# Splitting VectorE's far product in a graph scan, with GpSimd's adds in a new order

## The chip, the cores and the metric

The kernel runs on one core of one Trainium2 chip. The metric is the time of one execution in device microseconds (us). Engines are called as the profile calls them: PE is TensorE, DVE is VectorE, ACT is ScalarE, POOL is GpSimd, SP is SyncE.

## What is computed

Four graph layers follow each other, each with a residual and a layer norm: a gated graph network, five grouped graph convolutions, a graph attention, and a gated scan over the 128 nodes of 64 graphs. The change touches the scan alone:

```python
def step(h, i):
    x = jnp.take(h_e, i, axis=1)
    row = jnp.take(norm_adjT, i, axis=1)
    x_par = jnp.einsum('bj,bjd->bd', row, h)
    iou = x @ W_ioux.T + b_ioux + x_par @ W_iouh.T + b_iouh
    r, z = jnp.split(iou, 2, axis=1)
    r, z = (jax.nn.sigmoid(r), jax.nn.sigmoid(z))
    hc = jnp.tanh(x @ W_coux.T + b_coux + x_par * r @ W_couh.T + b_couh)
    h_new = z * x_par + (1.0 - z) * hc
    h = jax.lax.dynamic_update_slice(h, h_new[:, None, :], (0, i, 0))
    return (h, None)
h_out, _ = jax.lax.scan(step, h_e, jnp.arange(n))
```

Node i needs x_par, a sum over the new states of all nodes before it and the old states of those behind it, weighted by the normalized edges.

## The kernel before

The first three layers take some 750 us and are not touched. The scan (`gated_scan`) goes through the 128 nodes in 4 spans of 32 nodes, each of 4 blocks of 8. A tile of the scan is 128 features x 64 graphs, so one node is 64 columns and k nodes are k x 64. At the start of a span, matmuls give the sums over all nodes outside of it (`sums`, which the trace shows as `hn`, since it lies in that buffer). Within a span, the state of node n is added to the sums of later nodes in three ways:

- The next node, n+1, by a short chain on VectorE. x_par(n+1) = z x_par(n) coef + (1 - z) hc coef + sums(n+1). The first product by the coefficient is made by GpSimd from x_par(n) (line 1728, the "near product"), multiplied by z on VectorE (line 1821) and added to sums(n+1) as `early` (line 1837). near_z, (1 - z) coef, is line 1838, `late` = near_z hc is line 1770 behind the tanh, and `early` + `late` = x_near (line 1775), the x_par of the next node.
- The nodes n+2 and on, up to ten behind the block's first (in a span's last block only to its end): the new state (line 1780, shown as `hn`) times the coefficients, in one VectorE instruction, the "far product" (line 1786, `far`, two buffers by the parity of n). `FARS[n]` is its number of nodes: 9, 8, ... 2 over the 8 nodes of a block; 6, 5, ... 0 in the last block of a span. GpSimd adds it to `sums` in two instructions: the nearest of these nodes, n+2, by itself (line 1737, `near_added`), since `early` of the next step reads it, and then the rest (line 1744, `far_added`).
- Nodes further on by matmuls of whole blocks, added as a "correction" on VectorE (line 1833) ahead of `early` in five of the 32 steps: s=2 of three blocks and s=7 of two.

Here n = 8p + s is the node of a span, p its block and s its place in the block. Each engine runs its own list in the order in which the code is written, with semaphores between the engines. VectorE's order in a step n is: `late`, `fresh`, x_near, the state and the far product of node n-1 (all in `after_tanh`), then xr = r x_par (1817), the z products (1821), a correction if there is one, `early` (1837) and near_z (1838). The sigmoid of r comes from ScalarE (1692), the tanh too (1698). GpSimd's order is: the near product of n, the nearest's add of node n-1, the rest's add of node n-1, then in 12 of 32 steps the building of a matrix for the corrections (`step_mat`, 1711), and in the last block of three spans the cutting of edges for the next span (150). In between, TensorE runs the gates, corrections, and matmuls that only keep it busy (`keep_busy`, 1916). SP loads the coefficients of the block after the next (`load_coefs`) once a block's far products are made.

`alone(pool, ...)` is a wait that is always met; it takes the place of a second wait on one instruction.

Of the kernel before, what the change touches and what calls it, by code (L numbers as in the profile page):

```python
# [15 lines left out]
ALU = mybir.AluOpType  # L16
# [3 lines left out]
P = 128  # L20
B = 64
# [4 lines left out]
S = 8  # L26
# [140 lines left out]
def alone(eng, met):  # L167


    eng.wait_ge(met, 1)  # L170
# [1353 lines left out]
def gated_scan(nc, dram, X, adj, keep, space, x_fm, consts, ahead, near_coefs, x_kept, kept, out):  # L1524

    with ExitStack() as ctx:
# [3 lines left out]
        def sem(name):  # L1530
            return ctx.enter_context(nc.semaphore(name))
# [8 lines left out]
        sums = space[:, 0:16].rearrange("p b d -> p (b d)").rearrange("p (i b) -> p i b", b=B)  # L1540
# [3 lines left out]
        h_new = space[:, 56:64].rearrange("p b d -> p (b d)").rearrange("p (k n b) -> p k n b", k=2, b=B)  # L1544
# [11 lines left out]
        far = sb("far", [P, 2, REACH - 1, B])  # L1556
# [30 lines left out]
        near_x_ready, near_z_ready, zx_ready = sem("near_x_ready"), sem("near_z_ready"), sem("zx_ready")  # L1587
        corr_added, early_ready, late_ready = sem("corr_added"), sem("early_ready"), sem("late_ready")
        fresh_ready = sem("fresh_ready")
        far_ready, near_added, far_added = sem("far_ready"), sem("near_added"), sem("far_added")  # L1590
        h_ready = sem("h3_ready")
        h_turned, h_nm_ready, rows_in = sem("h_turned"), sem("h_nm_ready"), sem("rows_in")
        kept_in, stored = sem("kept_in"), sem("stored")
# [12 lines left out]
        def coef(n, count_from, count):  # L1606

            p, s = divmod(n, S)
            return coefs[:, p % 2, FIRST_OF[s] + count_from:FIRST_OF[s] + count_from + count]

        FARS = [last_target(n) - n - 1 for n in range(SPAN)]
# [5 lines left out]
        def corrections_before(span, p, s):  # L1617

            return span * len(CORRECTIONS) + sum(at < (p, s) for at in CORRECTIONS)
# [3 lines left out]
        @block_of_engines.sync  # L1623
        def _(sp):
            sp.sem_inc(rows_in, 16)

            def by_node(rows):

                return rows.rearrange("n (b g) d -> n b (g d)", g=NG)

            def load_kept(span):
                for p in range(BLOCKS):
                    block = span * BLOCKS + p
                    sp.dma_start(result[:, p].rearrange("p g d -> p (g d)"),
                                 by_node(x_kept[block * S:(block + 1) * S])).then_inc(kept_in, 16)

            def store(span):
                for p in range(BLOCKS):
                    block = span * BLOCKS + p
                    sp.dma_start(by_node(out[block * S:(block + 1) * S]),  # L1640
                                 result[:, p].rearrange("p g d -> p (g d)")).then_inc(stored, 16)
                sp.wait_ge(stored, (span + 1) * BLOCKS * 16)

            sp.wait_ge(kept, 16 * 8)
            load_kept(0)
            for span in range(P // SPAN):
                for p in range(BLOCKS):
                    block = span * BLOCKS + p

                    sp.wait_ge(h_nm_ready, 2 * (block + 1))  # L1650
                    sp.wait_ge(base_done, (span + 1) * NG)
                    sp.dma_start(by_node(X[block * S:(block + 1) * S]),
                                 h_nm[:, p].rearrange("p g d -> p (g d)")).then_inc(rows_in, 16)
                    if p == 0 and span + 1 < P // SPAN:
                        sp.wait_ge(sums_ready, span + 1)
                        load_inverse(sp, dram, inverse_fm, span + 1, inverse_in)
                    if p == BLOCKS - 1:

                        sp.wait_ge(rows_in, 16 * (block + 2))
                    if block + 2 < P // S:  # L1660

                        sp.wait_ge(far_ready, span * FAR_NODES + min(S * (p + 1), FAR_NODES))
                        load_coefs(sp, near_coefs, coefs, block + 2, coefs_in)
                sp.wait_ge(normed, span + 1)
                store(span)
                if span + 1 < P // SPAN:
                    load_kept(span + 1)
# [36 lines left out]
        @block_of_engines.gpsimd  # L1704
        def _(pool):
            def build(span, pair, half):

                groups = slice(2 * half, 2 * half + 2)
                alone(pool, consts["identity_in"])
                pool.wait_ge(pair_done, span * len(BLOCK_PAIRS) + pair + 1)  # L1710
                nc.gpsimd.tensor_tensor(
                    step_mat[:, pair % 2, groups],
                    between[:, bass.ds(span, 1), pair, groups].squeeze(1).unsqueeze(2).broadcast_to([P, 2, GB, S]),
                    same_graph[:].unsqueeze(1).broadcast_to([P, 2, GB, S]), ALU.mult).then_inc(step_ready, 1)


            when = {(0, 2): 0, (0, 5): 1, (1, 3): 2, (1, 7): 3, (2, 3): 4, (2, 6): 5}
            builds = {p * S + s + half: (pair, half) for (p, s), pair in when.items() for half in range(2)}
            for span in range(0, P // SPAN):
                for n in range(SPAN):  # L1720
                    p, s = divmod(n, S)
                    turn = span * SPAN + n + 1
                    if n + 1 < SPAN:
                        if s == 0:
                            pool.wait_ge(coefs_in[p % 2], (span * (BLOCKS // 2) + p // 2 + 1) * 16 * S)
                        alone(pool, consts["identity_in"])
                        pool.wait_ge(x_ready, turn)
                        nc.gpsimd.tensor_tensor(x_near[:, n % 2, 0], x_par(n), coef(n, 0, 1).squeeze(1),  # L1728
                                                ALU.mult).then_inc(near_x_ready, 1)
                    if n and FARS[n - 1] > 0:  # L1730

                        if n > 1:
                            alone(pool, consts["identity_in"])
                            pool.wait_ge(far_added, span * REST_NODES + min(n - 1, REST_NODES))
                        alone(pool, consts["identity_in"])
                        pool.wait_ge(far_ready, span * FAR_NODES + n)
                        nc.gpsimd.tensor_tensor(sums[:, n + 1], sums[:, n + 1], far[:, (n - 1) % 2, 0], ALU.add).then_inc(near_added, 1)  # L1737
                    if n and FARS[n - 1] > 1:

                        rows, count = slice(n + 2, n + 1 + FARS[n - 1]), FARS[n - 1]  # L1740
                        if (p, s) in CORRECTIONS:
                            alone(pool, consts["identity_in"])
                            pool.wait_ge(corr_added, corrections_before(span, p, s) + 1)
                        nc.gpsimd.tensor_tensor(sums[:, rows], sums[:, rows], far[:, (n - 1) % 2, 1:count], ALU.add).then_inc(far_added, 1)  # L1744
                    if n in builds:
                        build(span, *builds[n])
                    if p == BLOCKS - 1 and span + 1 < P // SPAN:
                        cut_edges(nc, adj_span, adj, keep, span + 1, s, span_cut)

                for p in range(BLOCKS):  # L1750
                    block = span * BLOCKS + p
                    pool.wait_ge(moments_ready, block + 1)
                    nc.gpsimd.tensor_tensor(mv[:, p, :, 1], mv[:, p, :, 1], consts["eps"][:, 0:NG],
                                            ALU.add).then_inc(var_eps, 1)
                    pool.wait_ge(var_eps, block + 1)
                    nc.gpsimd.tensor_tensor(rstd[:, p], mv[:, p, :, 1], consts["minus_half"][:, 0:NG],  # L1756
                                            ALU.pow).then_inc(rstd_ready, 1)

        @block_of_engines.vector
        def _(dve):  # L1760
            nc.vector.tensor_tensor(bias[:], bias_x[:], bias_h[:], ALU.add).then_inc(bias_ready, 1)

            def after_tanh(span, n):
# [17 lines left out]
                if FARS[n] > 0:  # L1781
                    if n > 1:

                        dve.wait_ge(far_added, span * REST_NODES + n - 1)
                    dve.wait_ge(h_ready, turn)
                    nc.vector.tensor_tensor(far[:, n % 2, 0:FARS[n]], coef(n, 1, FARS[n]),  # L1786
                                            h_new[:, p % 2, s].unsqueeze(1).broadcast_to([P, FARS[n], B]),
                                            ALU.mult).then_inc(far_ready, 1)

            dve.sem_inc(added, 1)  # L1790
            for span in range(0, P // SPAN):
# [16 lines left out]
                for n in range(SPAN):  # L1808
# [10 lines left out]
                    if n + 1 < SPAN:  # L1819
# [6 lines left out]
                        if (p, s) in CORRECTIONS:  # L1826
# [11 lines left out]
                        nc.vector.scalar_tensor_tensor(out=near_z, in0=gate_column(Z, n), scalar=1.0,  # L1838
                                                       in1=coef(n, 0, 1).squeeze(1), op0=ALU.subtract, op1=ALU.mult,
                                                       reverse0=True).then_inc(near_z_ready, 1)  # L1840
                        dve.wait_ge(early_ready, step)
                    else:
                        dve.wait_ge(h_ready, turn - 1)
# [320 lines left out]
```

## Time and profile before

| | |
|---|---|
| median of 3 runs | 1162.51 us (1157.18 to 1176.58) |
| the profiled execution | 1156.73 us, span 1154.9 us |
| VectorE busy | 860.3 us (74% of the span) |
| TensorE matmul busy | 967.5 us (84%) |
| GpSimd busy | 546.0 us (47%) |
| ScalarE busy | 483.3 us (42%) |

The span is the time from the first to the last instruction on the core. A row of the timeline has the start in us from the beginning of the span, the duration, the engine, the line, the operation and its tiles; what stands in brackets is the time in which the engine sat idle before it, and who ended that. Instructions of VectorE overlap at their ends, so the distance of two starts can be less than the duration of the first. The busy shares are means over four very different layers; the scan is read from its own stretches.

### The profile page before, as it was taken

The numbers are of one execution on the slowest core, as the hardware profiler recorded it, in microseconds if no ns is written. First come the engines' busy times: TensorE is split into PE (matmuls) and PEld (weight loads), VectorE is DVE, ScalarE is ACT, GpSimd is POOL, SyncE is SP. The second block draws the span as 40 slices with busy tenths as digits, with TensorE's granted clock in tenths as the row PEclk, the third lists the DMA queues.
The fourth block names the chain that finished last, engine by engine and source line by source line (L and its number), as shares of the span: only waits on it lengthen the run. The fifth ranks groups of instructions, "written<-read, shape, count | busy, mean of one in ns | idle before, by whom it ended". The sixth has DMA issues, their size and how long they took to land. (4 is left out here: it accounts for less than half of the span.)

```text
span 1154.9 us, 22478 instructions
## 1 busy us (share of the span) xinstructions
PE 967.5 (84%) x7517; PEld 632.6 (55%) x7517; DVE 860.3 (74%) x2855; ACT 483.3 (42%) x1130; POOL 546.0 (47%) x809
## 2 busy tenths in 40 slices
PE   8999999999999999995958982577777767776873
PEld 4565656555566565653747862455444544544551
DVE  3567777877677787777356999578878887878886
ACT  3444444444444444443316767633313322331331
POOL 2233534334343444433016756646736655664662
PEclk9999999999999999997989995589979999999997
DMA  5012110202011110200003004505444352734331
GB/s 166 3 40 61 40 38 20 75 10 74 20 40 48 38 41 17 60 15 8 16 20 61 3 14 163 214 2 130 115 142 107 70 124 90 155 89 142 70 79 47
DMA packets 74533, 77.07 MB, mean 67 GB/s; under 512 B 30705, under 2 KB 52529, under 8 KB 73905
## 3 DMA queue, kind: packets, MB, share of 16 engines
q1 hardware_dynamic: 73553, 75.14, 24.3%
q8 instruction: 59, 0.97, 0.4%
q14 instruction: 57, 0.47, 0.2%
q10 hardware_dynamic: 864, 0.49, 0.2%
HBM read 60.03 MB, written 11.38 MB: 62 GB/s over the span
## 5 line engine op out<-in xcount | busy, mean ns | idle before, releaser
L456 POOL TENSOR_TENSOR zh<-z,h 128x512 f32<-128x512 f32 x64 | 96.7, 1511 | 218.2 <-ACT z L391 218.2
L595 DVE TENSOR_TENSOR n<-n,z 128x512 f32<-128x512 f32 x80 | 71.7, 897 | 51.5 <-ACT n L401 51.2
L585 DVE SCALAR_TENSOR_TENSOR n_pre<-ps,b_hh,r 128x512 f32<-128x512 f32 x80 | 59.6, 745 | 65.4 <-ACT r L389 65.4
L389 ACT ACTIVATE r<-ps,b_rz 128x512 f32<-128x512 f32 x80 | 55.0, 687 | 118.5 <-PE ps L731 118.4
L1692 ACT ACTIVATE ps<-ps,bias 128x64 f32<-128x64 f32 x128 | 37.2, 290 | 146.4 <-PE ps L1889 146.4
L1744 POOL TENSOR_TENSOR hn<-hn,far 128x256 f32<-128x256 f32 (+7 forms) x116 | 87.8, 757 | 12.5 <-DVE hn L1833 12.5
L391 ACT ACTIVATE z<-ps,b_rz 128x512 f32<-128x512 f32 x80 | 55.0, 687 | 82.3 <-PE ps L735 82.3
L1889 PE MATMUL ps<-x_near,wh 128*32 128x64 f32 x2048 | 56.4, 229 | 36.3 <-DVE x_near L1775 31.7
L731 PE MATMUL ps<-agg_sb,w_both 128*128 128x512 f32 x160 | 83.0, 600 | 0.0
L686 PEld LDWEIGHTS ps<-h,w_hh 128*128 128x128 f32 x256 | 48.6, 190 | 61.2 <-issue 61.2
L735 PE MATMUL ps<-agg_sb,w_both 128*128 128x512 f32 x160 | 81.7, 592 | 0.0
L733 PE MATMUL ps<-agg_sb,w_both 128*128 128x512 f32 x160 | 81.7, 592 | 0.0
L1889 PEld LDWEIGHTS ps<-x_near,wh 128*32 128x32 f32 x2048 | 35.3, 111 | 79.9 <-DVE x_near L1775 76.1
L1728 POOL TENSOR_TENSOR x_near<-x_near,coefs 128x64 f32<-128x64 f32 x124 | 45.0, 363 | 69.0 <-DVE x_near L1775 37.4
L1786 DVE TENSOR_TENSOR far<-coefs,hn 128x576 f32<-128x576 f32 (+6 forms) x120 | 67.4, 561 | 13.3 <-DVE hn L1780 1.8
L387 ACT COPY agg_sb<-ps 128x512 f32<-128x512 f32 x80 | 46.9, 586 | 71.5 <-PE ps L719 71.5
L686 PE MATMUL ps<-h,w_hh 128*128 128x256 f32 x256 | 76.1, 379 | 0.0
L1916 PE MATMUL ps<-x_fm,identity 128*128 128x64 f32 (+3 forms) x232 | 75.1, 406 | 0.0
L1889 PE MATMUL ps<-xr,wh 128*32 128x64 f32 x1024 | 41.5, 234 | 39.4 <-DVE xr L1817 33.7
L1698 ACT ACTIVATE hc<-ps,bias 128x64 f32<-128x64 f32 x128 | 40.1, 313 | 72.4 <-PE ps L1889 72.4
L719 PEld LDWEIGHTS ps<-edges,h_rows 128*128 128x128 f32 x512 | 66.7, 191 | 3.8
L719 PE MATMUL ps<-edges,h_rows 128*128 128x128 f32 x512 | 67.5, 275 | 0.0
(223 smaller groups left out, 2415.3 us busy)
## 6 DMA issues: line engine op xcount, KB each, us to landing
coefs<-near_coefs SPq DMA_DIRECT2D x16, 320.0 KB, 6.8
coefs<-near_coefs SPq DMA_DIRECT2D x16, 288.0 KB, 7.1
h_in<-in_x_fm SPq DMA_DIRECT2D x16, 256.0 KB, 3.8
x_rows<-in_x_nm SPq DMA_DIRECT2D x16, 256.0 KB, 3.9
adj<-in_adj_nm SPq DMA_DIRECT2D x16, 256.0 KB, 3.0
X<-in_x_nm SPq DMA_DIRECT2D x8, 512.0 KB, 4.1
inverse_fm<-inverse_by_node SPq DMA_DIRECT2D x4, 1024.0 KB, 9.2
coefs<-near_coefs SPq DMA_DIRECT2D x16, 256.0 KB, 7.1
```

The source lines that it names most:

```text
L456: nc.gpsimd.tensor_tensor(zh[:, s, :], z[:, s, :], src[:, s, :], ALU.mult).then_inc(zh_ready, 1)
L585: nc.vector.scalar_tensor_tensor(out=n_pre[:, s, :], in0=ps[:, HN[s], :], scalar=b_hh[:, 2:3], in1=r[:, s, :], op0=ALU.add, op1=ALU.mult). ...
L595: nc.vector.tensor_tensor(n[:, s, :], n[:, s, :], z1[:, s, :], ALU.mult).then_inc(n_scaled, 1)
L686: nc.tensor.matmul(ps[:, HN[s], cols], w_hh[:, 2, :], state[:, s, cols], start=True, stop=True)
L719: one = nc.tensor.matmul(ps[:, SHARED[1 - s], g * P:(g + 1) * P], rows[:, s, g * P:(g + 1) * P], edges[:, s, g * P:(g + 1) * P], start=Tru ...
L731: nc.tensor.matmul(ps[:, R[s], :], w_both[:, layer, 0, :], agg_sb[:, s, :], start=False, stop=True).then_inc(r_done, 1)
L733: nc.tensor.matmul(ps[:, SHARED[s], :], w_both[:, layer, 2, :], agg_sb[:, s, :], start=True, stop=True).then_inc(n_done, 1)
L735: nc.tensor.matmul(ps[:, Z[s], :], w_both[:, layer, 1, :], agg_sb[:, s, :], start=False, stop=True).then_inc(z_done, 1)
L1744: nc.gpsimd.tensor_tensor(sums[:, rows], sums[:, rows], far[:, (n - 1) % 2, 1:count], ALU.add).then_inc(far_added, 1)
L1786: nc.vector.tensor_tensor(far[:, n % 2, 0:FARS[n]], coef(n, 1, FARS[n]), h_new[:, p % 2, s].unsqueeze(1).broadcast_to([P, FARS[n], B]), AL ...
L1889: one = nc.tensor.matmul(ps[rows, bank, column], wh[:, which, rows], moving, start=False, stop=True, skip_group_check=True)
L1916: nc.tensor.matmul(ps[:, TURN, 0:nodes * B], identity[:], x_fm[:, 0:nodes, :], start=True, stop=True, skip_group_check=True)
```

## The change

The far product is made in two instructions. The nearest node's part (64 columns, `first_ready`) stays where the whole product was, behind the new state. The other nodes' part (`spread_far`, `far_ready`) is issued one step later, behind near_z and ahead of `late`. On GpSimd the add of the rest of node n-2 stands in step n, behind the near product of n and ahead of the nearest's add of node n-1; before, the rest's add of node n-1 stood behind the nearest's add of n-1. The nearest's add waits for the rest's add ahead of it to complete, as the two can touch the same rows of `sums`. The wait for a correction moves with the add.

```diff
@@ sync
-                        sp.wait_ge(far_ready, span * FAR_NODES + min(S * (p + 1), FAR_NODES))
+                        sp.wait_ge(first_ready, span * FAR_NODES + min(S * (p + 1), FAR_NODES))
+                        sp.wait_ge(far_ready, span * REST_NODES + min(S * (p + 1), REST_NODES))
@@ gpsimd
+                    if n > 1 and FARS[n - 2] > 1:
+
+                        rows, count = slice(n + 1, n + FARS[n - 2]), FARS[n - 2]
+                        if divmod(n - 1, S) in CORRECTIONS:
+                            alone(pool, consts["identity_in"])
+                            pool.wait_ge(corr_added, corrections_before(span, *divmod(n - 1, S)) + 1)
+                        alone(pool, consts["identity_in"])
+                        pool.wait_ge(far_ready, span * REST_NODES + n - 1)
+                        nc.gpsimd.tensor_tensor(sums[:, rows], sums[:, rows], far[:, n % 2, 1:count], ALU.add).then_inc(far_added, 1)
                     if n and FARS[n - 1] > 0:
 
                         if n > 1:
                             alone(pool, consts["identity_in"])
                             pool.wait_ge(far_added, span * REST_NODES + min(n - 1, REST_NODES))
                         alone(pool, consts["identity_in"])
-                        pool.wait_ge(far_ready, span * FAR_NODES + n)
+                        pool.wait_ge(first_ready, span * FAR_NODES + n)
                         nc.gpsimd.tensor_tensor(sums[:, n + 1], sums[:, n + 1], far[:, (n - 1) % 2, 0], ALU.add).then_inc(near_added, 1)
-                    if n and FARS[n - 1] > 1:
-
-                        rows, count = slice(n + 2, n + 1 + FARS[n - 1]), FARS[n - 1]
-                        if (p, s) in CORRECTIONS:
-                            alone(pool, consts["identity_in"])
-                            pool.wait_ge(corr_added, corrections_before(span, p, s) + 1)
-                        nc.gpsimd.tensor_tensor(sums[:, rows], sums[:, rows], far[:, (n - 1) % 2, 1:count], ALU.add).then_inc(far_added, 1)
@@ vector, after_tanh
-                        dve.wait_ge(far_added, span * REST_NODES + n - 1)
+                        dve.wait_ge(far_added, span * REST_NODES + min(n - 1, REST_NODES))
+                        dve.wait_ge(near_added, span * FAR_NODES + n - 1)
                     dve.wait_ge(h_ready, turn)
-                    nc.vector.tensor_tensor(far[:, n % 2, 0:FARS[n]], coef(n, 1, FARS[n]),
-                                            h_new[:, p % 2, s].unsqueeze(1).broadcast_to([P, FARS[n], B]),
-                                            ALU.mult).then_inc(far_ready, 1)
+                    nc.vector.tensor_tensor(far[:, n % 2, 0], coef(n, 1, 1).squeeze(1), h_new[:, p % 2, s],
+                                            ALU.mult).then_inc(first_ready, 1)
+
+            def spread_far(span, n):
+
+                p, s = divmod(n, S)
+                nc.vector.tensor_tensor(far[:, n % 2, 1:FARS[n]], coef(n, 2, FARS[n] - 1),
+                                        h_new[:, p % 2, s].unsqueeze(1).broadcast_to([P, FARS[n] - 1, B]),
+                                        ALU.mult).then_inc(far_ready, 1)
@@ vector, the step, behind near_z
+                        if n and FARS[n - 1] > 1:
+                            dve.wait_ge(h_ready, turn - 1)
+                            spread_far(span, n - 1)
                         dve.wait_ge(early_ready, step)
```

On GpSimd, in the first block of a span, steps n=2 and n=3 before. Line 1728 is the near product, 1737 the nearest's add, 1744 the rest's add, 1711 step_mat:

```order
L1728 TENSOR_TENSOR x_near<-x_near,coefs 128x64
L1737 TENSOR_TENSOR hn<-hn,far 128x64
L1744 TENSOR_TENSOR hn<-hn,far 128x448
L1711 TENSOR_TENSOR step_mat<-between,same_graph 128x256
L1728 TENSOR_TENSOR x_near<-x_near,coefs 128x64
L1737 TENSOR_TENSOR hn<-hn,far 128x64
L1744 TENSOR_TENSOR hn<-hn,far 128x384
```

The same steps on GpSimd in the change. Line 1729 is the near product, 1739 the rest's add, 1747 the nearest's add, 1712 step_mat:

```order
L1729 TENSOR_TENSOR x_near<-x_near,coefs 128x64
L1739 TENSOR_TENSOR hn<-hn,far 128x512
L1747 TENSOR_TENSOR hn<-hn,far 128x64
L1712 TENSOR_TENSOR step_mat<-between,same_graph 128x256
L1729 TENSOR_TENSOR x_near<-x_near,coefs 128x64
L1739 TENSOR_TENSOR hn<-hn,far 128x448
L1747 TENSOR_TENSOR hn<-hn,far 128x64
```

The rest's add has moved from behind the nearest's add to ahead of it, and is that of one node earlier (512 columns where 448 stood).

On VectorE, at the same place (step n=1, up to the x_near of n=2), before. Line 1780 is the state, 1786 the far product, 1817 xr, 1821 the z products, 1837 `early`, 1838 near_z, 1770 `late`, 1771 `fresh`, 1775 x_near:

```order
L1780 TENSOR_TENSOR hn<-fresh,ps 128x64
L1786 TENSOR_TENSOR far<-coefs,hn 128x576
L1817 TENSOR_TENSOR xr<-x_near,ps 128x64
L1821 TENSOR_TENSOR ps<-x_near,ps 128x128
L1837 TENSOR_TENSOR early<-hn,ps 128x64
L1838 SCALAR_TENSOR_TENSOR ps<-ps,coefs 128x64
L1770 TENSOR_TENSOR ps<-ps,hc 128x64
L1771 SCALAR_TENSOR_TENSOR fresh<-ps,hc 128x64
L1775 TENSOR_TENSOR x_near<-early,ps 128x64
```

The same place on VectorE in the change. Line 1783 is the state, 1790 the first part of the product, 1796 its rest, 1827 xr, 1831 the z products, 1847 `early`, 1848 near_z, 1773 `late`, 1774 `fresh`, 1778 x_near:

```order
L1783 TENSOR_TENSOR hn<-fresh,ps 128x64
L1790 TENSOR_TENSOR far<-coefs,hn 128x64
L1827 TENSOR_TENSOR xr<-x_near,ps 128x64
L1831 TENSOR_TENSOR ps<-x_near,ps 128x128
L1847 TENSOR_TENSOR early<-hn,ps 128x64
L1848 SCALAR_TENSOR_TENSOR ps<-ps,coefs 128x64
L1796 TENSOR_TENSOR far<-coefs,hn 128x512
L1773 TENSOR_TENSOR ps<-ps,hc 128x64
L1774 SCALAR_TENSOR_TENSOR fresh<-ps,hc 128x64
L1778 TENSOR_TENSOR x_near<-early,ps 128x64
```

512 of the 576 columns have moved from ahead of xr to ahead of `late`.

## Rows read from the trace of the kernel before

**Rows 1.** Windows by L1775: stretch, length; VectorE busy (count), granted clock, DMA share, GB/s

```profile
758.79:836.23 77.44, 6.48 (x30) 0.96 0.37 92
858.76:936.70 77.94, 6.48 (x30) 0.96 0.42 105
958.92:1035.54 76.62, 6.49 (x30) 1.00 0.46 107
1057.76:1134.42 76.66, 6.49 (x30) 0.98 0.33 71
```

**Rows 2.** Timeline, one step with a short product, fourth span: start, duration, engine, line

```profile
1127.37 0.22 DVE L1775 TENSOR_TENSOR x_near<-early,ps 128x64 f32<-128x64 f32 x1
...
1127.73 0.32 POOL L1728 TENSOR_TENSOR x_near<-x_near,coefs 128x64 f32<-128x64 f32 x1 [0.71 <-DVE x_near L1775]
1127.88 0.38 DVE L1786 TENSOR_TENSOR far<-coefs,hn 128x192 f32<-128x192 f32 x1
...
1128.95 0.22 DVE L1837 TENSOR_TENSOR early<-hn,ps 128x64 f32<-128x64 f32 x1
...
1129.09 0.23 DVE L1838 SCALAR_TENSOR_TENSOR ps<-ps,coefs 128x64 f32<-128x64 f32 x1
1129.45 0.23 DVE L1770 TENSOR_TENSOR ps<-ps,hc 128x64 f32<-128x64 f32 x1
...
1129.72 0.22 DVE L1775 TENSOR_TENSOR x_near<-early,ps 128x64 f32<-128x64 f32 x1
```

**Rows 3.** Timeline, one step with the longest product, first span, second block

```profile
780.07 0.22 DVE L1775 TENSOR_TENSOR x_near<-early,ps 128x64 f32<-128x64 f32 x1
...
780.61 0.76 DVE L1786 TENSOR_TENSOR far<-coefs,hn 128x576 f32<-128x576 f32 x1
...
781.29 0.21 DVE L1817 TENSOR_TENSOR xr<-x_near,ps 128x64 f32<-128x64 f32 x1
...
781.54 0.32 POOL L1737 TENSOR_TENSOR hn<-hn,far 128x64 f32<-128x64 f32 x1 [0.79 <-DVE far L1786]
...
781.82 1.27 POOL L1744 TENSOR_TENSOR hn<-hn,far 128x512 f32<-128x512 f32 x1
781.89 0.22 DVE L1837 TENSOR_TENSOR early<-hn,ps 128x64 f32<-128x64 f32 x1 [0.19 <-POOL hn L1737]
```

**Rows 4.** Timeline of GpSimd behind the first span: an operation and one that depends on it

```profile
845.26 0.20 POOL L1753 TENSOR_TENSOR mv<-mv,eps 128x4 f32<-128x4 f32 x1 [8.75 <-DVE mv L1860]
845.54 1.01 POOL L1756 TENSOR_TENSOR rstd<-mv,minus_half 128x4 f32<-128x4 f32 x1
```

**Rows 5.** Groups by form, GpSimd: count, busy us, mean ns, idle before it

```profile
L1744 POOL TENSOR_TENSOR hn<-hn,far 128x512 f32<-128x512 f32 x12 | 15.2, 1266 | 0.0
...
L1744 POOL TENSOR_TENSOR hn<-hn,far 128x64 f32<-128x64 f32 x16 | 5.1, 319 | 0.0
```

**Rows 6.** Groups by form, VectorE: the far product and the corrections

```profile
L1786 DVE TENSOR_TENSOR far<-coefs,hn 128x512 f32<-128x512 f32 x12 | 9.1, 759 | 1.0
L1786 DVE TENSOR_TENSOR far<-coefs,hn 128x320 f32<-128x320 f32 x16 | 9.1, 568 | 1.8 <-DVE hn L1780 0.2
...
L1833 DVE TENSOR_TENSOR hn<-hn,ps 128x320 f32<-128x320 f32 x12 | 5.8, 487 | 1.7 <-POOL hn L1737 1.7
...
L1833 DVE TENSOR_TENSOR hn<-hn,ps 128x192 f32<-128x192 f32 x8 | 2.8, 354 | 0.0
...
L1786 DVE TENSOR_TENSOR far<-coefs,hn 128x64 f32<-128x64 f32 x4 | 1.0, 248 | 0.4
```

**Rows 7.** Timeline: a far product and GpSimd's near product at the same time

```profile
788.75 0.74 DVE L1786 TENSOR_TENSOR far<-coefs,hn 128x384 f32<-128x384 f32 x1
...
789.03 0.63 POOL L1728 TENSOR_TENSOR x_near<-x_near,coefs 128x64 f32<-128x64 f32 x1
```

**Rows 8.** Windows, fourth span: PE, PEld, DVE, ACT, POOL busy, then granted clock

```profile
1080.00:1084.00 4.00, 2.94 (x51) 2.24 (x54) 3.36 (x15) 0.87 (x4) 2.62 (x5) 1.00 0.93 118
1084.00:1088.00 4.00, 3.39 (x57) 2.15 (x49) 3.27 (x13) 1.30 (x5) 3.35 (x8) 0.80 1.02 196
```

More of the change, by code:

```diff
@@ L1589, in gated_scan @@
         fresh_ready = sem("fresh_ready")
-        far_ready, near_added, far_added = sem("far_ready"), sem("near_added"), sem("far_added")
+        first_ready, far_ready, near_added, far_added = sem("first_ready"), sem("far_ready"), sem("near_added"), sem("far_added")
         h_ready = sem("h3_ready")
```

## The prediction

> **What bounds the kernel now.** The change lies in the scan alone, so I first cut the scan out of the trace. A window view of the write of x_near (L1775), from the first to the last of each span of 32 nodes, gives four stretches of 77.44, 77.94, 76.62 and 76.66 us, 30 steps each, 308.66 us together [rows 1]: 2.57 us for a step. The reader should see that this is a recurrence: 120 steps in a row, in which nothing counts but the time from one x_near to the next.
>
> Then I read the timeline of a step with a short far product [rows 2], with X for the start of x_near. It lasts 1129.72 - 1127.37 = 2.35 us. GpSimd's near product starts at X + 0.36, VectorE's far product at X + 0.51, `early` at X + 1.58. From `early` to the next instruction, near_z, it is 0.14, from near_z to `late` 0.36 (`late` waits for near_z's own completion), from `late` to the next x_near 0.27. This 2.35 is the floor: the steps with small products all have it, and nothing in the change shortens that chain.
>
> A step with a long far product [rows 3] shows what lengthens it. The product of 576 columns starts at 780.61, and xr can start only 0.68 later, 0.08 less than the product's own 0.76 (I use 0.07). GpSimd's add of the nearest node waits for the whole product, starts at 781.54, and `early` starts 0.35 after that. The long add (512 columns, 1.27 us) comes behind, and nobody waits for it: before the next step's near product it is done. So before, a step costs 2.35 plus what of the far product doesn't fit, and GpSimd's long add is free. All that can be won is 308.66 less 120 floors and the corrections: see the second rival.
>
> **The change part by part.** VectorE's product is cut in two: 64 columns stay behind the state, and the rest (k x 64 columns) goes behind near_z of the next step. It covers the same elements with one more instruction in 116 steps. GpSimd does the same adds, but the order in its queue is new: near product of node n, then the rest of node n-2, then the nearest of n-1. The nearest's add waits for the rest's add to complete. `early` still waits for the nearest's add. That puts the long add, formerly free, into the recurrence.
>
> GpSimd's new chain, from rows: near product at X + 0.36; the next add 0.28 later (two adds behind each other: 781.54 to 781.82, [rows 3]); the rest's add takes P; then the wait for its own completion. GpSimd waiting for itself is shown in [rows 4]: an operation of 0.20 us, the dependent one 0.28 after its start, so 0.08 over its length. The nearest's add to `early` is 0.35. So `early` can't start before X + 0.36 + 0.28 + P + 0.08 + 0.35 = X + 1.07 + P. P runs in a straight line from 0.32 us for 64 columns to 1.27 for 512 [rows 5]: 0.45, 0.59, 0.72, 0.86, 1.00 and 1.13 between. Against the 1.58 of today it is late from P = 0.51 on, that is, from 192 columns.
>
> VectorE's new chain: `early` to near_z 0.14, near_z to the rest's product another 0.14 (nothing to wait for), to `late` its duration D less 0.07, `late` to x_near 0.27: 0.48 + D in place of 0.77. D from [rows 6], straight lines between: 0.25, 0.33, 0.41, 0.49, 0.57, 0.63, 0.70, 0.76 us for 64 to 512 columns. The 0.13 us of waiting for near_z covers only the smallest.
>
> A step is then the longest of 2.35, 1.58 + 0.48 + D = 2.06 + D, and 1.07 + P + 0.48 + D = 1.55 + P + D. In step s of a block (n = 8p + s), P belongs to node n-2 and D to node n-1, in all blocks of a span but the last: s=2: P 512 and D 448 columns, 1.55 + 1.27 + 0.70 = 3.52; s=3: 3.31; s=4: 3.12; s=5: 2.90; s=6: 2.68; s=7: 2.47; s=0: 2.35 (the sum is under the floor); s=1: 2.06 + 0.76 = 2.82. The corrections (L1833) stand between the nearest's add and `early` before and after, and lengthen a step by their 0.487 or 0.354 us [rows 6] and 0.04 for their completion: 0.53 at s=2 of three blocks, 0.39 at s=7 of two. Block 0, s=1 to 7: 20.82. Blocks 1 and 2: 2.35 + 20.82 + 0.92 = 24.09 each. In the last block the products are smaller (5, 4, 3, 2 and 1 nodes): 2.35, 2.63, 3.43, 2.68, 2.47, 2.35, 2.35, together 18.26. A span: 87.26; four: 349.0. Against 308.66 that is **+40.4 us**. This is the main term.
>
> Collision of the two engines. The first product (X + 0.51 to 0.76) will run while the rest's add starts (X + 0.64). [rows 7] has the nearest case: GpSimd's near product, begun at 789.03 while VectorE's product ran to 789.49, took 0.63 instead of 0.32, so about two thirds of the 0.46 us of overlap were lost. Two thirds of 0.12 are 0.08 us, in the 21 steps a span that GpSimd sets: 84 x 0.08 = **+7**; bounds 0 (no loss) and 84 x 0.25 = 21 (the length of the first product). The rest's product will meet step_mat and the edge cuts on GpSimd; D's mean contains such meetings today, so I add nothing.
>
> The Trainium skill (SBUF — State Buffer, "Who interferes with whom") says that a VectorE instruction with two SBUF inputs contends with a GpSimd instruction that reads SBUF, and that the one issued second blocks fully. The rows agree only in part, since the late comer lost 0.31 of 0.46 us. By the page the rest's add would wait all of the 0.12 us, 10 us in place of 7.
>
> TensorE's clock. In three of the four spans it wasn't at 2.4 GHz throughout: granted 0.96, 0.96, 1.00, 0.98 [rows 1]. Once it fell in the middle of a span, to 0.80 over a stretch of 4 us [rows 8], and that span is 0.04 us longer than the one at 1.00. Where it was 0.96, at the start of a span, 0.8 to 1.3 us were lost. The changed kernel gives TensorE the same columns in longer steps, so I expect more falls; in a step that GpSimd sets, the late sigmoid has slack (`early` has 0.2 to 0.8 us over 1.58) and the fall is hidden. For a fall in each of the 12 full blocks I take 0.3 us, between 0.04 and 1.3: **+4**, bounds 0 and 16.
>
> Costed at nothing: the two waits of the loads of coefficients (SP) come about a step later than before, and the coefficients are for the block after the next, 20 us away; if that cover were gone, a block would start with a wait for the loads. VectorE's added wait for near_added is met a step before. The end of the scan and the normalization don't change.
>
> Sum, on the profiled execution's own time: 1156.73 + 40.4 + 7 + 4 = **1208 us**. Its time is the fast end of the runs shown (1157.18 to 1176.58, median 1162.51); a median of the changed kernel may lie some us higher for the same reason.
>
> **The rivals.**
> 1. GpSimd's queue doesn't matter: the rest's add gets out of the way in time and only VectorE's chain counts. Every step is then 2.35 or 2.06 + D: a block of s=1 to 7 is 18.31, a span 18.31 + 2 x 21.58 + 17.62 = 79.09, four 316.4: +7.7, **1164**. For it: the product it adds is ready a step ahead. Against it: the add stands behind the near product of node n, which waits for x_near, so it can't begin before X + 0.64.
> 2. The change does what its words say: both parts are hidden, the first by the sigmoid, the rest by the tanh, and each step is at the floor: 4 x (30 x 2.35 + 3 x 0.53 + 2 x 0.39) = 291.5, 17.2 us less: **1140**, not slower. One condition decides: the nearest's add must start by X + 1.23 (`early` less 0.35). With P it starts at X + 0.72 + P, so it holds up to 0.51 us, or 128 columns; 21 of 30 steps have more. Even all of it is 1.5%.
> 3. The first product is held by the rest's add for its whole length. The nearest's add then starts at X + 0.64 + P, plus 0.25 for the product and 0.17 from its end to the add (780.61 + 0.76 to 781.54, [rows 3]): 0.34 more in 84 steps, 28.6 in place of 7: **1230**. Against it: the first product starts 0.13 before the add, and in [rows 2] a product that started inside GpSimd's near product was not held until its end. The page named above would give this if the add came first.
> 4. TensorE's clock is low for half of the scan, some 175 us. A span at 0.96 lost 0.82 us for 3.1 us at the low level, 0.26 per us; in the steps without slack (s=7, 0, 1: 3 of 8) that is 175 x 3/8 x 0.26 = 17 in place of 4: **1221**. The Trainium skill (TensorE: Matmul & The Clock Gate, "What's actually happening") describes a gate set by how busy the engine has been of late; the row of the fall agrees in kind, coming behind long steps.
>
> **How the numbers follow.** The forecast has 0.67, rival 4 0.12, rival 3 0.06, rival 1 0.10, rival 2 0.05. The predicted time is the forecast's, 1208. The range's low end is 1156.73 + 40.4 with no loss from collision or clock, less 10 for a GpSimd chain that is 0.12 shorter in 84 steps (the wait for itself, 0.08, and the issue behind the near product, 0.04): 1187. Its high end is the forecast with the collision's upper bound (1222) and half of rival 4's 13: 1228. That leaves out rivals 1 to 3. About 2% is what a measurement of this kernel can tell from no change, some 23 us. Slower by over 2%: forecast, rivals 3 and 4, 0.85; within 2%: rivals 1 and 2, 0.14; faster by over 2% would need more than all steps at the floor: 0.01.
>
> **What would show it.** In the changed profile: steps at s=2 of 3.5 us (4.0 with a correction) and at s=1 of 2.8; VectorE idle before `early` for GpSimd's nearest add, some 33 us in all (1.07 + P less 1.58, over 84 steps); that add starting right behind the long one; the first product 0.25 us and xr no longer behind it. I am wrong if `early` starts at X + 1.6 at s=2 or 3 (rival 1 or 2), if the first product takes over 0.5 us (rival 3), or if the granted clock is under 0.8 over the scan (rival 4).

## The result and the profile after

The changed kernel takes 1235.47 us (median; 1233.78 to 1235.61) against 1160.9 us of the kernel before (median of four runs, 1157.18 to 1176.58): a ratio of 1.0626, 95% interval 1.0562 to 1.0691. It is slower, as forecast, but by more: 1208 was forecast, with a range to 1228. The profiled execution has 1235.61 us, 78.9 more than that of before.

The same windows as [rows 1], from x_near to x_near of each span's 30 steps, in the changed kernel (stretch and length, busy time and count of x_near's own line 1778, granted clock, DMA share, GB/s):

```profile
760.96:855.80 94.84, 6.37 (x30) 0.60 0.31 75
878.86:974.54 95.68, 6.38 (x31) 0.61 0.35 85
997.55:1094.44 96.89, 6.36 (x30) 0.59 0.36 83
1117.12:1214.03 96.91, 6.38 (x31) 0.58 0.26 56
sum 384.32, DVE 25.48; mean DVE 6.37
```

The 120 steps take 384.3 us instead of 308.7: 75.7 of the 78.9 us are here. In the same rows stands the surprise: the granted clock is 0.58 to 0.61, where it was 0.96 to 1.00. With the two levels, 1.0 for 2.4 GHz and 0.5 for 1.2 GHz, that is about 80% of the stretch at 1.2 GHz: (1 - 0.6) / 0.5.

First the step that GpSimd sets, s=3 of the second block (third span; VectorE's view, then GpSimd's):

```profile
1030.53 0.21 DVE L1778 TENSOR_TENSOR x_near<-early,ps 128x64 f32<-128x64 f32 x1
...
1031.07 0.23 DVE L1790 TENSOR_TENSOR far<-coefs,hn 128x64 f32<-128x64 f32 x1
1031.50 0.22 DVE L1827 TENSOR_TENSOR xr<-x_near,ps 128x64 f32<-128x64 f32 x1 [0.21 <-ACT ps L1693]
...
1032.77 0.22 DVE L1847 TENSOR_TENSOR early<-hn,ps 128x64 f32<-128x64 f32 x1 [0.77 <-POOL hn L1747]
1032.91 0.23 DVE L1848 SCALAR_TENSOR_TENSOR ps<-ps,coefs 128x64 f32<-128x64 f32 x1
1033.05 0.79 DVE L1796 TENSOR_TENSOR far<-coefs,hn 128x384 f32<-128x384 f32 x1
1033.76 0.22 DVE L1773 TENSOR_TENSOR ps<-ps,hc 128x64 f32<-128x64 f32 x1
...
1034.02 0.21 DVE L1778 TENSOR_TENSOR x_near<-early,ps 128x64 f32<-128x64 f32 x1
```

```profile
1030.88 0.32 POOL L1729 TENSOR_TENSOR x_near<-x_near,coefs 128x64 f32<-128x64 f32 x1 [1.98 <-DVE x_near L1778]
1031.16 1.13 POOL L1739 TENSOR_TENSOR hn<-hn,far 128x448 f32<-128x448 f32 x1
1032.42 0.32 POOL L1747 TENSOR_TENSOR hn<-hn,far 128x64 f32<-128x64 f32 x1
1032.70 0.72 POOL L1712 TENSOR_TENSOR step_mat<-between,same_graph 128x256 f32<-128x256 f32 x1
```

xr is ready at X + 0.97 and the z products 0.2 later, but `early` sits idle for 0.77 us until GpSimd's nearest add, which stands behind the long one. It starts at X + 2.24 instead of X + 1.58. Then the rest's product of 384 columns takes 0.79 us beside step_mat on GpSimd, where the prediction's D was 0.63. The step lasts 3.49 us, where the model had 3.31. Compare [rows 3]: there the long add came behind the nearest's, and nobody waited for it.

Then a step in which GpSimd's adds are short (64 columns) and VectorE's product is long: s=1 of the third block, all engines:

```profile
1049.42 1.06 PE L1922 MATMUL ps<-identity,hn 128*128 128x128 f32 x4
1049.43 0.21 DVE L1778 TENSOR_TENSOR x_near<-early,ps 128x64 f32<-128x64 f32 x1
...
1050.42 0.65 PE L1902 MATMUL ps<-x_near,wh 128*32 128x64 f32 x16
...
1050.54 0.32 POOL L1747 TENSOR_TENSOR hn<-hn,far 128x64 f32<-128x64 f32 x1
...
1051.05 0.31 ACT L1693 ACTIVATE ps<-ps,bias 128x64 f32<-128x64 f32 x1
...
1051.40 0.22 DVE L1827 TENSOR_TENSOR xr<-x_near,ps 128x64 f32<-128x64 f32 x1 [1.17 <-ACT ps L1693]
```

GpSimd's nearest add is done at X + 1.43 and holds nothing up. What is late is the sigmoid of r: TensorE is still at the transposes of the last block (1.06 us for four, at the low clock), the gate starts at X + 0.99, and xr starts at X + 1.97. In the step of [rows 2] it started at X + 0.98:

```profile
1128.35 0.22 DVE L1817 TENSOR_TENSOR xr<-x_near,ps 128x64 f32<-128x64 f32 x1
```

This step lasts 3.70 us; the model had 2.82. In the groups of the page the same shows as a sum: xr's idle time ahead of it, put down to ScalarE's sigmoid.

```profile
L1827 DVE TENSOR_TENSOR xr<-x_near,ps 128x64 f32<-128x64 f32 x128 | 28.3, 221 | 71.2 <-ACT ps L1693 71.2
```

Not all of these 71.2 us are a loss, since the shorter first product leaves VectorE idle there in any case; how much is, the runs below tell.

Last, the durations by form, for the adds on GpSimd (line 1739) and the first part of the product (line 1790):

```profile
L1739 POOL TENSOR_TENSOR hn<-hn,far 128x512 f32<-128x512 f32 x12 | 15.2, 1267 | 0.1
```

```profile
L1790 DVE TENSOR_TENSOR far<-coefs,hn 128x64 f32<-128x64 f32 x120 | 28.8, 240 | 15.5 <-DVE hn L1783 0.5
```

The long add takes what it took in [rows 5], 1.27 us, and the first product 0.24: they don't slow each other down here, though in the step above both run from 1031.16 to 1031.30.

### The profile page after: what moved, and what is told of

Read it like the earlier page. It is cut to its first block and busy times, and to the rows that moved or that the text cites. A ratio compares the mean times of both kernels' runs of the same rounds, so it can differ in the third digit from the quotient of the medians.

```text
span 1233.8 us, 22721 instructions
## 1 busy us (share of the span) xinstructions
PE 1079.8 (88%) x7517; PEld 711.9 (58%) x7517; DVE 871.9 (71%) x2971; ACT 484.3 (39%) x1130; POOL 542.2 (44%) x809
## 5 line engine op out<-in xcount | busy, mean ns | idle before, releaser
L1729 POOL TENSOR_TENSOR x_near<-x_near,coefs 128x64 f32<-128x64 f32 x124 | 39.7, 320 | 200.6 <-DVE x_near L1778 167.2
L1929 PE MATMUL ps<-x_fm,identity 128*128 128x64 f32 (+3 forms) x232 | 109.4, 570 | 0.0
L1902 PE MATMUL ps<-x_near,wh 128*32 128x64 f32 x2048 | 75.9, 289 | 25.1 <-DVE x_near L1778 21.4
L1902 PEld LDWEIGHTS ps<-x_near,wh 128*32 128x32 f32 x2048 | 47.9, 145 | 83.7 <-DVE x_near L1778 73.4
L1827 DVE TENSOR_TENSOR xr<-x_near,ps 128x64 f32<-128x64 f32 x128 | 28.3, 221 | 71.2 <-ACT ps L1693 71.2
L1902 PE MATMUL ps<-xr,wh 128*32 128x64 f32 x1024 | 52.4, 293 | 19.5 <-DVE xr L1827 17.2
```

The lines of the kernel that those rows point to most:

```text
L1902: one = nc.tensor.matmul(ps[rows, bank, column], wh[:, which, rows], moving, start=False, stop=True, skip_group_check=True)
L1929: nc.tensor.matmul(ps[:, TURN, 0:nodes * B], identity[:], x_fm[:, 0:nodes, :], start=True, stop=True, skip_group_check=True)
```

## The experiments

The theory after this look: two things share the loss, GpSimd's long add in the recurrence (as forecast) and TensorE's clock, which the longer steps let fall. The rivals: the clock is a bystander and the chain was sized too low; or cutting VectorE's product costs it. The runs were made in three comparisons, in which the kernel before had medians of 1176.9, 1169.52 and 1172.22 us, with single runs from 1165.3 to 1194.01, all over the 1156.73 of its profiled execution. So the 120 steps are compared trace to trace, one trace for each kernel, by the same windows as above. The number of columns is the one that each step's matmuls are filled up to by those that only keep TensorE busy; 640 is the kernel's own.

| kernel | 120 steps, us | granted clock of the four spans | median, us |
|---|---|---|---|
| before | 308.66 | 0.96 to 1.00 | see above |
| changed | 384.32 | 0.58 to 0.61 | 1235.47 |
| changed, 960 columns in every step | 369.74 | 0.96 to 1.00 | 1219.44 |
| changed, 960 in the long steps | 358.79 | 0.92 to 1.00 | 1210.78 |
| the same without step_mat builds | 353.28 | 0.91 to 0.98 | 1203.42 |
| the same (with builds), rest's add cut to 64 columns | 322.54 | 0.92 to 0.98 | 1167.98 |
| GpSimd's order alone | 378.32 | 0.60 to 0.69 | 1229.64 |
| the same, 960 in the long steps | 362.75 | 0.91 to 0.98 | 1211.79 |
| two nodes in the first part | 362.23 | 0.68 to 0.74 | 1202.78 |
| the same, 960 in the long steps | 329.76 | 0.96 to 1.00 | 1179.69 |
| before, 960 columns | 325.90 | 0.98 to 1.00 | 1177.51 |
| before, 704 columns | 319.94 | 0.84 to 0.98 | 1167.76 |
| before, 448 columns | 335.55 | 0.57 to 0.62 | 1186.46 |

**Bring the clock back, first try.** Fill up to 960 columns in every step (issued as two matmuls where they are over 448 columns):

```diff
-                return max(0, 640 - columns) // B * B
+                return max(0, 960 - columns) // B * B
```

> The changed kernel with more of the matmuls that only keep TensorE busy: 960 columns a step instead of 640. Clock theory (most of what the forecast missed is TensorE's clock, granted 0.58 to 0.61 over the scan, which makes the sigmoid late at s=6, 7, 0 and 1): granted clock over 0.95 in the scan, the steps at s=7, 0 and 1 back at 2.5, 2.4 and 2.9 us from 3.3, 3.05 and 3.7, time 1205 to 1215. Rival (GpSimd's chain or its collisions with VectorE were sized too low, the clock is a bystander): the clock comes back and the time stays above 1225.

The clock was back at 0.96 to 1.00, the time at 1219.44, between the two theories: ratio 1.0399 (1.0329 to 1.0469). In the third span s=7 and s=0 came back, from 3.27 and 3.05 us to 2.87 and 2.52, and s=1 only from 3.70 to 3.34. Its control was the same edit in the kernel before.

> The kernel before with the same 960 columns, as the control. If the columns themselves cost nothing, it is at 1153 to 1161, with the start of spans 1 and 2 a microsecond shorter; if they are in the way of the gates in its short steps, over 1170, and then the same columns cost the changed kernel something too.

1177.51, the same as the kernel before beside it (ratio 1.002, 0.9985 to 1.0055), but its steps sum to 325.9 at full clock:

```profile
sum 325.90, DVE 25.90; mean DVE 6.48
```

So against the trace at 640 columns, 308.7 us, the columns themselves cost 17 us. xr waits 29.8 us for the sigmoid there, in place of 10.7: they are in the way of the gates in short steps, and the first try undercounts the clock.

**Bring the clock back, only where there is room.**

```diff
-                return max(0, 640 - columns) // B * B
+                return max(0, (960 if 2 <= s <= (6 if p < 3 else 3) else 640) - columns) // B * B
```

> The changed kernel with 960 columns to keep TensorE busy only in the long steps (s=2 to 6 of the full blocks, s=2 and 3 of a span's last), 640 as before in the others. Clock theory: granted 0.95 or more in the scan; the 120 steps sum to 352 to 360 us, as the changed kernel's own steps at 2.4 GHz would, against 384 in it; time 1203 to 1210. Rival (the columns or something else): the sum stays over 368.

```profile
759.93:850.50 90.57, 6.39 (x30) 0.92 0.32 79
873.45:963.06 89.61, 6.39 (x30) 0.98 0.36 91
986.17:1075.85 89.68, 6.38 (x31) 1.00 0.38 90
1098.74:1187.67 88.93, 6.42 (x30) 1.00 0.28 61
sum 358.79, DVE 25.59; mean DVE 6.40
```

The first window has a low stretch left at its start (0.92). From 384.3 to 358.8: **25.5 us are the clock's**. The steps agree with that: s=2 to 5 of the first three blocks, which got the columns, lasted the same in both kernels (0.2 us of difference in 48 steps), so the columns cost nothing there, and the gain lies at s=6, 7, 0 and 1 (16.8 us) and in the spans' last blocks (9.0). The rest, 358.8 - 308.7 = 50.1, is not the clock's. The median, 1210.78, is a little over the 1203 to 1210 expected; ratio to before 1.0357 (1.0303 to 1.041).

**The low clock without the change.** The kernel before with 448 columns in place of 640 in the same line.

> The kernel before with fewer columns to keep TensorE busy, 448 a step instead of 640. If TensorE's clock alone costs what the changed kernel shows: granted under 0.75 in the scan, 120 steps of 325 to 345 us, 1175 to 1195. If the low clock costs nothing without longer steps: 309 and 1157 to 1162.

```profile
sum 335.55, DVE 25.91; mean DVE 6.48
```

With the clock at 0.57 to 0.62 the old order loses 335.6 - 308.7 = 26.9 us too. So the clock's price needs no long steps: the old order pays about what the changed kernel pays.

**Take GpSimd's long add out.** The add keeps its place but covers one node:

```diff
-                        nc.gpsimd.tensor_tensor(sums[:, rows], sums[:, rows], far[:, n % 2, 1:count], ALU.add)
+                        nc.gpsimd.tensor_tensor(sums[:, n + 1], sums[:, n + 1], far[:, n % 2, 1], ALU.add)
```

> The changed kernel, clock held, with GpSimd's rest's add cut to one node's 64 columns, so that its sums miss all but the first of the rest. It leaves VectorE's cost of the split alone: 2.06 + D, 120 steps of 316 to 326 us, 1164 to 1174. If GpSimd's long add is not what is waited for, it stays over 345.

```profile
sum 322.54, DVE 25.72; mean DVE 6.43
```

As expected: 358.8 - 322.5 = 36.3 us go with the length of the add. What is left over the kernel before, 13.9, is VectorE's split with its collisions, and the columns and the clock at 0.92 to 0.98; no run takes these apart.

**GpSimd's order alone**, in the kernel before, first with its own columns, then with 960 in the long steps:

> The kernel before with the change's order on GpSimd alone: the rest's add of node n-2 ahead of the nearest's add of n-1; VectorE's product whole and in its old place. If GpSimd's chain is the cause, early starts at X + 1.12 + P and a step is 1.89 + P: 3.0 at s=3, 331 us for the 120 steps, +23, so 1180 with the clock held and up to 1195 where it falls. If GpSimd's order doesn't matter and VectorE's product ahead of late is the cause: 1157 to 1163.

> GpSimd's new order alone, VectorE's product whole and in its old place, with the clock held by the same columns. GpSimd's chain: a step is 1.89 + P where that is over the old step; 120 steps sum to 331 us (+23), time 1178 to 1188. If the chain overlaps more than I think: under 320. If it collides with VectorE's product: over 340.

That missed: 378.3, and 362.8 with the clock held, where 331 was expected; the second expectation's case of a collision with VectorE's product, over 340, is what came. The groups by form show it (GpSimd's rest's adds in the second run):

```profile
L1738 POOL TENSOR_TENSOR hn<-hn,far 128x512 f32<-128x512 f32 x12 | 20.5, 1710 | 0.1
...
L1738 POOL TENSOR_TENSOR hn<-hn,far 128x320 f32<-128x320 f32 x16 | 17.5, 1096 | 0.0
```

The add of 512 columns takes 1.71 us instead of 1.27, because VectorE's whole product, still behind the state, starts just ahead of it. One such pair, VectorE and then GpSimd:

```profile
1021.05 0.56 DVE L1789 TENSOR_TENSOR far<-coefs,hn 128x384 f32<-128x384 f32 x1
```

```profile
1021.15 1.32 POOL L1738 TENSOR_TENSOR hn<-hn,far 128x384 f32<-128x384 f32 x1
```

The add of 384 columns is 1.00 alone (the forecast's line), so it lost 0.32 of the 0.46 us in which both ran, and the product lost nothing. With the longer adds for P, 1.89 + P gives the steps that GpSimd sets: 3.21 us at s=4, where 3.21 was measured, and with the correction's 0.53 4.13 at s=2, where it was 4.14. Cutting VectorE's product takes this collision away, but puts D ahead of `late` instead. With the clock held the two edits together cost about what GpSimd's alone costs (358.8 against 362.8 us, medians 1210.78 and 1211.79).

**Put the rest's add behind the nearest's again.** With two nodes in the first part, the rest is needed a step later:

```diff
-                    nc.vector.tensor_tensor(far[:, n % 2, 0], coef(n, 1, 1).squeeze(1), h_new[:, p % 2, s],
+                    first = min(2, FARS[n])
+                    nc.vector.tensor_tensor(far[:, n % 2, 0:first], coef(n, 1, first),
...
-                        nc.gpsimd.tensor_tensor(sums[:, n + 1], sums[:, n + 1], far[:, (n - 1) % 2, 0], ALU.add)
+                        nc.gpsimd.tensor_tensor(sums[:, n + 1:n + 1 + first], sums[:, n + 1:n + 1 + first],
+                                                far[:, (n - 1) % 2, 0:first], ALU.add)
+                    if n > 1 and FARS[n - 2] > 2:
+                        rows, count = slice(n + 2, n + FARS[n - 2]), FARS[n - 2]
...
+                        nc.gpsimd.tensor_tensor(sums[:, rows], sums[:, rows], far[:, n % 2, 2:count], ALU.add)
```

> VectorE's product split as in the change, but with two nodes (128 columns) in the first part, so that the rest's add is needed a step later and stands behind the nearest's add on GpSimd again; GpSimd adds the two nodes in one instruction. GpSimd theory: the long add is out of the recurrence, a step is 2.35 or 2.06 + D with D of one node less, 310 us for the 120 steps: 1156 to 1166. If splitting VectorE's product is what costs, it stays over 1190.

> Two nodes in the first part, GpSimd's rest's add behind the nearest's again, and the clock held by 960 columns in the long steps. With the clock at 2.4 GHz its steps in the run before sum to about 326 us: 1170 to 1180. What it is over 310 would then be VectorE's and GpSimd's meeting, since rest's product and rest's add start together there. If it is 315 or less, the low clock explained that run alone.

Its own columns let the clock fall here too (0.68 to 0.74; 362.2, not 310: a miss). With the clock held it is 329.8 us and 1179.69, ratio 1.0074 (1.0047 to 1.0101). So the long add can leave the recurrence (`early` waits 0.9 us in all for GpSimd, in place of 31.6 in the changed kernel with the clock held), but the split gains nothing: rest's product and rest's add now run at the same time, and this time it is mostly VectorE that comes second.

```profile
L1806 DVE TENSOR_TENSOR far<-coefs,hn 128x320 f32<-128x320 f32 x12 | 12.5, 1043 | 0.0
```

1.04 us for 320 columns, where the run with the short adds has 0.53:

```profile
L1796 DVE TENSOR_TENSOR far<-coefs,hn 128x320 f32<-128x320 f32 x16 | 8.5, 529 | 0.0
```

**Take the builds away**, with the clock held: 44 of 48 cut to 8 columns.

```diff
...
+                    nc.gpsimd.tensor_tensor(step_mat[:, pair % 2, 2 * half, 0], same_graph[:, 0], same_graph[:, 0],
+                                            ALU.mult).then_inc(step_ready, 1)
```

> The changed kernel with the clock held (960 columns in the long steps) and with 44 of the 48 step_mat builds on GpSimd cut to 8 columns each, so that the corrections use wrong matrices. It takes away what VectorE's rest's product meets on GpSimd. If that meeting is the rest of what the forecast missed (the product of 384 columns took 0.77 us beside a build, 0.62 alone): 120 steps of 348 to 354 us against 358.8, time 5 to 10 us under that of the same kernel with builds. If builds are hidden: 357 to 360.

```profile
sum 353.28, DVE 25.84; mean DVE 6.46
```

358.8 - 353.3 = 5.5 us, as expected: the rest's product meets the build that GpSimd starts behind the nearest's add. The granted clock was a little lower in this run (0.91 to 0.98), so 5.5 is a lower bound if anything: s=2 to 6 of the first three blocks alone are 7.2 us shorter.

**Steady the kernel before.** 704 columns in the same line.

> The kernel before with 704 columns a step instead of 640. If its spread from run to run is TensorE's clock at the edge of falling: granted 0.97 or more in the scan, 120 steps of 307 to 312 us and runs within 5 us of each other, at 1157 to 1163. If 64 columns more are already in the way of the gates: 1165 to 1172, as 960 columns gave 1177.

```profile
758.07:842.20 84.13, 6.48 (x30) 0.84 0.34 85
```

1167.76, ratio 0.9967 (0.9938 to 0.9996), runs within 5.9 us of each other. The profile shows the clock low in the first span all the same, so the expected steps didn't come. The runs spread less than those of before (20 us); whether the columns did that stays open. No version here beats the kernel before by more than 2%.

## Why the prediction was right and wrong

**Which kernel is faster, and the main mechanism: right.** GpSimd's long add entered the recurrence. Its chain was forecast to put `early` at X + 1.07 + P, 2.20 for 448 columns; it starts at X + 2.24. The 0.04 is the wait for itself: 1031.16 + 1.13 to 1032.42 is 0.13, not the 0.08 of [rows 4]. VectorE's part (0.14, 0.14, D less some 0.08, 0.27) is as forecast, but for D itself beside a build. `early` was to wait some 33 us for GpSimd; it waits 21.4 in the changed kernel, where VectorE already waits longer for the sigmoid ahead of xr (71.2 us against 35.8), and 31.6 with the clock held. With clock and builds out of the way the 120 steps cost 353.3 - 308.7 = 44.6 us; the main term was 40.4.

**The clock: the step that failed.** The prediction said "For a fall in each of the 12 full blocks I take 0.3 us", together +4, with a bound of 16. Measured: 25.5. The clock didn't fall once in a block, it stayed low for some 80% of the scan (0.8 x 384 = 307 us), the spans' last blocks included. It was right that the steps which GpSimd sets hide the low clock, and that s=7, 0 and 1 pay for it: the step shown above has xr 0.99 late. [rows 8] showed the fall behind the longest steps of before; the working took from that how much one fall costs, and not that steps of that length would now follow each other in every block. The Trainium skill (TensorE: Matmul & The Clock Gate, "What's actually happening") has the clock follow how busy the engine has been of late; fewer columns in the kernel before lowered it and more in the changed one brought it back, which agrees. So do the two other kernels here with longer steps and the columns of before, at 0.60 to 0.69 and 0.68 to 0.74.

Rival 4 named the right cause, and was too small twice over. Its 175 us, "half of the scan", given as the bad case with a chance of 0.12, were 307. And its price has a slip: a span of 77.44 us at 0.96 was 77.44 x 0.04 / 0.5 = 6.2 us at the low level, not 3.1, so 0.82 us are 0.13 for each us and not 0.26. Over three of eight steps that is 0.05 us for each us at the low level, where 25.5 / 307 = 0.083 was measured; s=6 and the last blocks, which it left out, pay too. That its own 17 / 175 = 0.097 comes so near is luck.

**The collision of the first product with the rest's add, +7: not there.** The long add took 1267 ns against 1266 in [rows 5], the first product 0.24 us. The working took two thirds of the overlap, from one pair that overlapped by 0.46 us; an overlap of 0.13 costs nothing at all (see the last section). Rival 3, in which the product is held, falls with it: in 118 of 120 steps the product is at 0.32 us or under. In two the add started 0.26 us ahead of it, and there the product took 0.42 and 0.95.

**The builds, "I add nothing": 5.5 us missed.** D's mean of before contained some meetings, but the rest's product now stands exactly where GpSimd starts a build.

**The sum.** The steps missed 384.3 - 360.1 = 24.2 us, with 360.1 for 308.7 + 51.4: clock +21.5, builds +5.5, first collision -7, and 4.2 that are left, 353.3 against the model's 349.0. These 4.2 are not GpSimd's chain. In the run without builds the 72 steps s=2 to 7 of the first three blocks are 0.6 us under the model. Three single steps are 2.4 over it (3.56, 3.48 and 3.34 us), where windows of 3 or 4 us show the clock at 0.50 to 0.79. And 2.3 are in the last blocks of the first three spans, where GpSimd cuts the edges for the next span and the rest's product meets that:

```profile
838.64 0.73 POOL L150 TENSOR_TENSOR adj_span<-adj,keep 128x256 f32<-128x256 f32 x1
838.99 0.60 DVE L1801 TENSOR_TENSOR far<-coefs,hn 128x192 f32<-128x192 f32 x1
```

In the run with short adds the product of 192 columns takes 0.38 us on average. In the fourth span, where GpSimd has no edges to prepare, the same steps are at the model's length. So "I add nothing" missed this meeting too. Another 3.3 us of the 78.9 lie outside of the 120 steps; they weren't looked into.

**Rivals 1 and 2** fall with `early` at X + 2.24. Rival 1 priced VectorE's part alone at 7.7 us. The run with short adds is 13.9 over the kernel before, with collisions, columns and a clock not quite at its full level in it, so it neither confirms that price nor refutes it.

**The range** ended at 1228, since it added only half of rival 4's extra 13 us, and gave a low clock over most of the scan no place. At the measured price of 25.5 in place of 4 the sum is 1208 - 4 + 25.5 = 1229.5, over the range by the clock alone.

## What to carry to other kernels

An operation that is free because it stands last in its engine's queue is free by its place; moved ahead of one that the recurrence waits for, it costs its length, less what slack there was (here 1.07 + P against 1.58), in every step, however early its input is ready. And where matmuls are there only to hold TensorE's clock, they are sized for a step's length: a change that makes the steps longer has to be priced with the clock at its low level for the whole loop, and an experiment on such a loop needs a control of the clock, or it measures two things at once.

## What the runs showed of the hardware that was not expected

When a VectorE product with two operands in SBUF and a GpSimd add overlapped, the one that started second lost time and the first lost nothing that shows, whichever engine it was. What was lost is not a share of the overlap (the prediction had two thirds, for GpSimd alone), but the overlap less some 0.14 us. The rest's adds that started behind VectorE's whole product, in the run with GpSimd's order alone and the clock held, against the same adds in the kernel before (means, us):

| columns of product and add | pairs | overlap | add | add in the kernel before | lost |
|---|---|---|---|---|---|
| 64 | 4 | 0.13 | 0.32 | 0.32 | 0.00 |
| 128 | 15 | 0.19 | 0.50 | 0.45 | 0.05 |
| 256 | 14 | 0.33 | 0.91 | 0.72 | 0.19 |
| 384 | 12 | 0.47 | 1.32 | 1.00 | 0.32 |
| 512 | 12 | 0.58 | 1.71 | 1.27 | 0.44 |

With VectorE second, in the run with two nodes in the first part and the clock held:

```profile
873.18 1.00 POOL L1756 TENSOR_TENSOR hn<-hn,far 128x384 f32<-128x384 f32 x1
873.45 1.07 DVE L1806 TENSOR_TENSOR far<-coefs,hn 128x320 f32<-128x320 f32 x1
```

The overlap with the add is 0.73 us, and the product takes 1.07 instead of 0.53: 0.54 lost. And in the changed kernel, where the rest's add starts 0.10 behind the first product and overlaps it by 0.13, neither loses anything. A product of 64 columns that started inside GpSimd's near product took its usual 0.23. The Trainium skill (SBUF — State Buffer, "Who interferes with whom") has the port that the two engines share as an exclusive lock, where the order of issue decides who blocks. The order agrees; the time lost is 0.14 to 0.19 us less than the overlap here, and no run shows why.

The clock's level is worth 26.9 us to a scan whose TensorE work is small matmuls in a chain (448 against 640 columns in the kernel before).
